# Value-sum copies moved to VectorE, the gate's relu to GpSimd as a maximum, and the call orders set anew

### What is the reference?

```
logits = (x @ wr)                        # 16 heads x 4 nodes; top 2 -> tk_idx, tk_w
for n in range(4):                       # per node: own positions, own rotation, own mask
    scores = einsum(q rotated by pos[..., n], k rotated by pos[..., n]) * SCALE
    probs  = softmax(where(causal & member[n], scores, NEG))
    outs.append(probs @ v)
y = (tk_w[..., None] * take(outs, tk_idx)).sum(3);  attn = y @ wo

s = x @ Win + bin_                       # 64 channels
h = relu(s[..., None] * W1 + b1)         # 64 x 16
g = (h * W2).sum(-1) + b2
ffn = g @ Wout + bout
out = x_in + attn + ffn
```

### Which lines change?

Two jobs on other engines, and other orders.

- `keep_yT` (PSUM to `yT`, 128x256, eight a sequence) goes from ScalarE to VectorE as a copy.
- The gate's relu leaves ScalarE. GpSimd forms `max(w1*s, -b1)` in its stead; since relu(w1*s + b1) = max(w1*s, -b1) + b1, the missing `b1` goes through `w2_out` into the output bias once, by eight one-column matmuls in the prologue.
- The call lists of SyncE, TensorE, ScalarE, VectorE and GpSimd are put in other orders; the calls themselves stay, apart from the two moves.

```diff
-            def relu(b, par, c):                                   # ScalarE
-                if c == 0:
-                    act.wait_ge(sT_made, b + 1)
-                    wait(act, out_mm, b)
-                fn(hT[:, c], sT[:, par], ACT.Relu, bias=b1_sb[:, c:c + 1], scale=w1_sb[:, c:c + 1]).then_inc(relu_made, 1)
-            def keep_yT(b, hp, par):                               # ScalarE
-                fn(yT[:, par, hp], p_pt[:, 0:256], ACT.Copy).then_inc(yT_made, 1)
...
+            def keep_yT(b, hp, par):                               # VectorE
+                dve.wait_ge(y_mm, b * HP + hp + 1)
+                if hp == 0:
+                    wait(dve, out_mm, b - 1)
+                nc.vector.tensor_copy(yT[:, par, hp], p_pt[:, 0:256]).then_inc(yT_made, 1)
...
+                ts(minus_b1[:, :], b1_sb[:, :], -1.0, None, ALU.mult)
...
+            def hinge(b, par, c):                                  # GpSimd
+                if c == 0:
+                    pool.wait_ge(sT_made, b + 1)
+                    wait(pool, out_mm, b)
+                    pool.sem_inc(pool_waited, 1)
+                ts(hT[:, c], sT[:, par], w1_sb[:, c:c + 1], minus_b1[:, c:c + 1], ALU.mult, ALU.max).then_inc(relu_made, 1)
...
-                mm(p_pt[:, 0:1], wout_two[0:64, :], b2_sb[0:64, :], start=True, stop=True).then_inc(bias_mm, 1)
...
+                mm(p_pt[:, 0:1], wout_two[0:64, :], b2_sb[0:64, :], start=True, stop=False)
+                for c in range(HC):
+                    last = mm(p_pt[:, 0:1], w2_out[:, c, :], b1_sb[:, c:c + 1], start=False, stop=(c == HC - 1))
+                last.then_inc(bias_mm, 1)
...
                 scale(b, 8, par)                                   # GpSimd's order
-                add_rotated(b, 7, 1)
                 scale(b, 9, par)
+                hinge(b, par, 0)
+                hinge(b, par, 1)
...
+                hinge(b, par, 7)
                 if more:
                     multiply_k(b + 1, 0)
                 scale(b, 10, par)
+                scale(b, 11, par)
...
                 invert0(b, 10)                                     # VectorE's order
-                if not first(b):
-                    add_residual(b - 1, 1 - par)
+                keep_yT(b, 3, par)
+                merge(b, 6, 0)
+                invert0(b, 11)
                 invert1(b, 9)
-                merge(b, 6, 0)
                 weigh1(b, 9, par)
                 combine(b, 9)
```

More of the change, by code:

```diff
@@ L290, in steps @@
             def steps(b, par, more, more2):
+                place(b, 3, par)
+                place(b, 2, par)
+                replicate(b, 3, par)
+                replicate(b, 4, par)
                 if more2:
                     load_ln(b + 2, par)
[L293 to L296, removed]
                 replicate(b, 5, par)
                 place(b, 4, par)
+                place(b, 5, par)
+                place(b, 6, par)
+                place(b, 7, par)
                 replicate(b, 6, par)
-                place(b, 5, par)
                 replicate(b, 7, par)
@@ L304, in steps @@
                     replicate(b + 1, 0, 1 - par)
-                place(b, 7, par)
-                place(b, 6, par)
-                if more:
+                    replicate(b + 1, 1, 1 - par)
                     place(b + 1, 1, 1 - par)
-                    replicate(b + 1, 1, 1 - par)
-                    replicate(b + 1, 2, 1 - par)
                 if not first(b):
@@ L519, in steps @@
                     transpose_probs(b - 1, 13, 6)
+                if more:
+                    positions(b + 1, 1 - par)
+                if not first(b):
                     mix_values(b - 1, 6, 1 - par, 14)
                 scores(b, 0, 2)
-                if more:
-                    positions(b + 1, 1 - par)
                 scores(b, 1, 0)
@@ L535, in steps @@
                 scores(b, 2, 0)
+                if more:
+                    transpose_positions(b + 1)
                 if not first(b):
@@ L538, in steps @@
                 if more:
-                    transpose_positions(b + 1)
+                    turn(b + 1, 0)
+                project_q(b, 4, par)
                 scores(b, 2, 1)
[L541 to L544, removed]
                 scores(b, 2, 2)
                 project_q(b, 5, par)
+                if more:
+                    turn(b + 1, 1)
+                transpose_probs(b, 0, 0)
                 transpose_probs(b, 1, 0)
                 scores(b, 3, 0)
-                if more:
-                    turn(b + 1, 1)
                 mix_values(b, 0, par, 2)
                 scores(b, 3, 1)
-                transpose_probs(b, 2, 1)
+                scores(b, 3, 2)
                 if more:
                     turn(b + 1, 2)
-                scores(b, 3, 2)
+                transpose_probs(b, 2, 1)
+                project_k(b, 3, par)
                 transpose_probs(b, 3, 1)
+                scores(b, 4, 0)
+                mix_values(b, 1, par, 4)
                 if more:
                     turn(b + 1, 3)
-                project_k(b, 3, par)
-                mix_values(b, 1, par, 4)
-                scores(b, 4, 0)
+                project_q(b, 6, par)
                 scores(b, 4, 1)
+                transpose_probs(b, 4, 2)
+                scores(b, 4, 2)
                 if more:
                     values(b + 1, 1 - par)
-                project_q(b, 6, par)
-                transpose_probs(b, 4, 2)
-                scores(b, 4, 2)
                 transpose_probs(b, 5, 2)
+                project_q(b, 7, par)
+                scores(b, 5, 0)
                 if not first(b):
                     project_out(b - 1, 1 - par, 0, more)
[L572 to L575, removed]
                 scores(b, 5, 1)
@@ L578, in steps @@
                     project_out(b - 1, 1 - par, 1, more)
-                transpose_probs(b, 7, 3)
                 scores(b, 5, 2)
+                mix_values(b, 2, par, 6)
+                if not first(b):
+                    project_out(b - 1, 1 - par, 2, more)
+                transpose_probs(b, 6, 3)
                 if more:
                     project_k(b + 1, 0, 1 - par)
[L583 to L587, removed]
                 scores(b, 6, 0)
@@ L590, in steps @@
                     transpose_out(b - 1)
+                transpose_probs(b, 7, 3)
+                if more:
+                    project_q(b + 1, 0, 1 - par)
+                mix_values(b, 3, par, 8)
                 scores(b, 6, 1)
                 transpose_probs(b, 8, 4)
+                if more:
+                    project_q(b + 1, 1, 1 - par)
+                scores(b, 6, 2)
+                transpose_probs(b, 9, 4)
                 if more2:
                     transpose_x(b + 2, par)
-                scores(b, 6, 2)
-                transpose_probs(b, 9, 4)
-                scores(b, 7, 0)
                 if more:
-                    project_q(b + 1, 1, 1 - par)
-                scores(b, 7, 1)
+                    project_k(b + 1, 1, 1 - par)
                 if more2:
                     logits(b + 2, par)
-                if more:
-                    project_k(b + 1, 1, 1 - par)
+                scores(b, 7, 0)
+                scores(b, 7, 1)
             def finish(b, par):
@@ L753, in prologue @@
                 keep_logits(1, 1)
-                act.wait_ge(ffn_step, 2)
             def steps(b, par, more, more2):
+                if not first(b):
+                    exps(b - 1, 15, 0)
                 keep_later(b, 0, 0)
@@ L769, in steps @@
                 keep_later(b, 1, 0)
+                exps(b, 0, 0)
                 if not first(b):
                     keep_probsT(b - 1, 14)
-                exps(b, 0, 0)
                 exps(b, 1, 0)
                 keep_later(b, 1, 1)
+                keep_later(b, 1, 2)
                 exps(b, 0, 1)
-                keep_later(b, 1, 2)
                 if not first(b):
                     keep_probsT(b - 1, 15)
+                if more:
+                    keep_codes(b + 1, 1 - par)
@@ L779, in steps @@
                 keep_k(b, 2)
                 if more:
[L781 to L784, removed]
+                    keep_positions(b + 1)
                 exps(b, 1, 1)
                 if more:
-                    keep_positions(b + 1)
+                    keep_whole(b + 1, 0)
+                keep_later(b, 2, 0)
+                exps(b, 2, 0)
+                exps(b, 3, 0)
@@ L788, in steps @@
+                exps(b, 2, 1)
                 keep_later(b, 2, 1)
-                exps(b, 2, 0)
+                keep_later(b, 2, 2)
+                keep_probsT(b, 0)
                 if more:
[L791 to L795, removed]
+                    keep_whole(b + 1, 1)
+                    absolutes(b + 1, 1 - par, 0)
                 keep_probsT(b, 1)
@@ L797, in steps @@
                 exps(b, 3, 1)
+                if more:
+                    slot_exps(b + 1)
                 keep_later(b, 3, 0)
```

(231 more changed lines are left out.)

63 lines of the change are left out of this document (21 added, 42 removed).

### What does the profiler show before the change?

One profiled execution on the slowest core, in us unless ns is written; L12 is line 12 of the kernel. 1 busy time (PEld: TensorE's weight loads), 2 busy tenths in 40 slices (PEclk: granted clock), 3 DMA queues, 4 the chain that ended last, 5 costly groups with the idle time before them and its releaser, 6 DMA issues.

```text
span 2548.2 us, 66719 instructions
## 1 busy us (share of the span) xinstructions
PE 2300.0 (90%) x17506; PEld 1451.3 (57%) x17506; DVE 2021.2 (79%) x5446; ACT 2242.0 (88%) x6755; POOL 1749.0 (69%) x1803
## 2 busy tenths in 40 slices
PE   1789899998999989999898999989999898999997
PEld 0456566555565556556555665555556565666555
DVE  4778788887887978788887888878778887888875
ACT  1699899898998989999898998989989898999995
POOL 1667677676776767777676776767767666777773
PEclk9899999999999999999999999999999999999998
DMA  3322222222222222222222222322222222222220
GB/s 108 71 64 63 66 67 58 63 64 62 67 68 53 67 59 67 68 63 57 66 60 68 67 64 51 73 60 67 61 62 60 65 67 67 61 65 60 69 63 16
DMA packets 85058, 162.24 MB, mean 64 GB/s; under 512 B 21457, under 2 KB 47441, under 8 KB 84657
## 3 DMA queue, kind: packets, MB, share of 16 engines
q1 hardware_dynamic: 84656, 157.56, 26.8%
HBM read 14.87 MB, written 4.19 MB: 7 GB/s over the span
## 4 chain that ended last, share of the span: by engine, by line
PE 55%; ACT 18%; issue 12%; DVE 9%; POOL 1%; DVEq 1%; ACTq 0%; POOLq 0%
PE p_sum L430 12%; PE p_alt L430 11%; PE p_pt L458 6%; PE p_pt L447 6%; PE p_qk L398 3%; PE p_misc L473 3%; PE p_qk L399 3%; ACT cs L682 2%; PE p_sum L438 2%; DVE merged L1015 2%; ACT hT L688 2%; PE p_alt L438 2%; ACT cs L681 2%; DVE probs L1052 2%; ACT later L695 2%
## 5 line engine op out<-in xcount | busy, mean ns | idle before, releaser
L1341 POOL TENSOR_SCALAR scaled<-exp,recip,wslot 128x128 f32<-128x128 f32 (+1 forms) x1024 | 505.0, 503 | 676.8 <-DVE recip L1031 676.8
L1323 POOL TENSOR_TENSOR prod_k<-k_sb,pair_cs 128x1024 f32<-128x1024 f32 x256 | 605.6, 2366 | 35.5 <-DMA pair_cs<-cs 35.2
L1023 DVE TENSOR_REDUCE neg_max<-merged 128x4 f32<-128x1024 f32 (+1 forms) x512 | 474.1, 942 | 2.2
L430 PE MATMUL p_sum<-rot 64*128 64x256 f32 (+1 forms) x2048 | 427.6, 497 | 0.0
L430 PE MATMUL p_alt<-rot 64*128 64x512 f32 (+1 forms) x2048 | 415.3, 484 | 0.0
L1004 DVE TENSOR_TENSOR prod_q<-p_qk,pair_cs 128x1024 f32<-128x1024 f32 x256 | 311.9, 1219 | 45.6 <-PE p_qk L399 42.5
L1332 POOL TENSOR_TENSOR rot<-prod_q 128x512 f32<-128x512 f32 x256 | 326.1, 1274 | 23.7 <-DVE prod_q L1004 18.0
L1332 POOL TENSOR_TENSOR rot<-prod_k 128x512 f32<-128x512 f32 x256 | 326.3, 1275 | 18.7
L458 PE MATMUL p_pt<-probsT,v_sb 128*64 128x256 f32 (+1 forms) x2048 | 228.3, 345 | 119.2 <-ACT probsT L719 90.9
L447 PE MATMUL p_pt<-cst,probs 128*128 128x128 f32 x1536 | 269.9, 285 | 42.2 <-DVE probs L1052 28.4
L719 ACT ACTIVATE probsT<-p_pt 128x384 f32<-128x384 f32 x512 | 247.0, 482 | 63.4 <-PE p_pt L447 62.4
(11 more groups left out here) (144 smaller groups left out, 5010.8 us busy)
## 6 DMA issues: line engine op xcount, KB each, us to landing
pair_cs<-cs SPq DMA_DIRECT2D x1024, 128.0 KB, 2.3
code_pair<-code SPq DMA_DIRECT2D x512, 8.0 KB
x_ln<-in_L_attn_x_dram SPq DMA_DIRECT2D x32, 128.0 KB, 2.1
x_out<-in_L_attn_x_dram SPq DMA_DIRECT2D x32, 128.0 KB, 2.1
out_dram<-x_out SPq DMA_DIRECT2D x32, 128.0 KB, 2.2
wq_sb<-in_L_attn_wq_dram SPq DMA_DIRECT2D x1, 512.0 KB, 7.8
wo_sb<-in_L_attn_wo_dram SPq DMA_DIRECT2D x1, 512.0 KB, 5.4
cst<-shape_constants SPq DMA_DIRECT2D x1, 384.0 KB, 3.6
```

The source lines that it names most:

```text
L430: mm(to, q, key, start=(factor is code_pair), stop=False)
L1023: nc.vector.tensor_reduce(neg_max[:, m, to], merged[:, m, cols].rearrange("p (a j) -> p a j", a=4), AX.X, ALU.max, negate=True).then_inc(m ...
L1323: tt(prod_k[:, :, :].rearrange("p c (s i) -> p c s i", s=2), k_sb[:, kv % 2].rearrange("p c (o i) -> p c o i", o=1).broadcast_to([128, 2, ...
L1341: ts(scaled[:, r, cols], exp0[:, r, cols], recip0[:, r, n:n + 1], wslot[:, par, n, g, 0:1], ALU.mult, ALU.mult).then_inc(scaled_made, 1)
```

### How fast was the old version?

| | before |
|---|---|
| time, median of 3 runs | 2552.8 us (2548.55 to 2553.84) |
| profiled execution, its own time | 2549.95 us |
| its span | 2548.2 us |
| TensorE matmul busy | 2300.0 us (90%) |
| ScalarE busy | 2242.0 us (88%) |
| VectorE busy | 2021.2 us (79%) |
| GpSimd busy | 1749.0 us (69%) |
| granted TensorE clock, mean | 0.982 of full speed |

### What happened to the run time?

New time over old: 1.1004, so slower.

The kernel after takes 2808.1 us (median of 4 runs, 2800.4 to 2812.4) against 2552.2 us before (median of 4): a ratio of 1.1004, 95% interval 1.0979 to 1.1029. It is 256 us slower, 8.0 us for each of the 32 sequences; 55 us faster was forecast. The profiled execution spans 2810.6 us.

A forecast was written before the change was run, and what follows sets the result against it. The prediction took TensorE as the nearest limit, busy 2248.5 of 2420 us in the steady stretch, with 171 us idle to win from. It summed 2553 - 55 = about 2498 us, range 2440 to 2565 us.

The forecast's parts named there:

- a maximum at 555 ns: GpSimd gains 256 maxima at about 555 ns, 142 us, going to about 1860 us, still below TensorE.
- the other side: GpSimd's 4.4 us block delays head 10's scaling and VectorE; 3 us per sequence reach TensorE: about 2594 us; slower: 0.20.
- the 55 us: TensorE loses roughly a third of its 171 us of idle time, as ScalarE's copies come sooner behind their transposes.
- slower as a whole: Whole kernel slower than before: chance 0.20, against 0.72 for faster by over 0.2% and 0.08 for within 0.2%.
- ScalarE stops being the second limit: Relu and copies leaving ScalarE take off 232.7 us, some 10% of its work, so it no longer stands next to TensorE.

### Why was the prediction wrong?

**The outcome.** The change lost 256 us (2552.2 to 2808.1 us) for two causes that add. The larger is the price of the maximum on GpSimd: with a multiply in its place, nothing else changed, the kernel took 2657.6 us, 151 us less. The other is VectorE's new order, which sets the layer norm and a slot selection beside GpSimd's work, where they last until GpSimd's instruction ends: with these two calls moved away from most of that work, the kernel took 2707.4 us, 101 us less. With both edits it took 2563.7 us, 244 us less, and still 0.5 to 0.9% more than before.

**The term that was mis-sized.** The prediction priced a maximum at 555 ns, from the scaling on the same engine with the same operand shapes, 142 us in all. It measured 1218 ns, 308 us. The shape and the kinds of operands were the same; the second operation was not, and replacing it by a multiply brought 561 ns. The row gave the price of two multiplies, and the prediction took it for the price of the instruction. In the forecast sum this work cost nothing at all, because GpSimd and VectorE would stay less busy than TensorE over the whole stretch. They did stay so (2026 and 2196 us against TensorE's 2334 of 2680 us), and the time was lost all the same: what counts is that the block stands ahead of one call that VectorE, and then TensorE, waits for.

**The path was right.** The prediction named the other side: eight maxima in one block ahead of the scaling of head 10, with VectorE's in-order list waiting there. That is what the trace shows: a block of 9.6 us, VectorE idle for 3.85 us ahead of the combination of head 10, TensorE idle for 3.1 us behind it. The 3 us a sequence that this rival let reach TensorE were thus about right, though with a block put at 4.4 us. Its 2594 us fell short because it still counted the 55 us as won and had neither the slower clock nor the stretch of VectorE's calls; and slower as a whole had a chance of 0.20. With the maxima alone put into the kernel before, its other orders unchanged, the time was 2744.6 us, and VectorE waited 201.9 us for the scaled slot, against 14.3 us before.

**TensorE lost clock on top.** The prediction counted idle time only. With the multiply in place of the maximum, the span of the profiled execution fell by 156 us: 91 us of matmul busy time (2388.6 to 2297.7 us for the same 17522 matmuls; mean granted clock 0.950 to 0.985) and only 65 us of idle time. After an idle time of 3.1 us four matmuls took 1.92 us, at a granted clock of 0.50, that took 1.02 us ten microseconds earlier.

**What the prediction didn't look at.** It took the reordered calls to keep their durations. The layer norm went from 376 to 1790 ns, the selection from 282 to 1737 ns; in one sequence the layer norm's two calls lasted 3.75 us, to the end of GpSimd's key products, and TensorE waited 2.0 us for the merge behind them. Together the two groups kept VectorE busy for 168 us, against 30 us before. The Trainium skill, "SBUF — State Buffer", section "Who interferes with whom", says that VectorE and GpSimd share a pair of SBUF ports which one of them holds for a whole instruction, that VectorE needs it with two SBUF inputs, against a GpSimd instruction that reads SBUF, or in a two-port mode of one-input instructions, and that the other side then blocks. The trace agrees in when the calls end: the layer norm (one SBUF input, a tensor-scalar) and the selection (two) ended 0.08 and 0.15 us after GpSimd's instruction, and the combination of the two slots, which reads one operand in PSUM, stayed at 347 ns. That the layer norm ran in such a mode, no run shows.

**The gain that didn't come.** "ScalarE stops being the second limit" was right: TensorE's waits for the transposed probabilities fell from 90.9 to 20.5 us in the run with both losses cut down. The 55 us did not follow. In that run TensorE's idle time was 266 us (2560.3 - 2294.6), before it was 248 us (2548.2 - 2300.0). Other waits had come: transposes waited 72.2 us for the value-sum copies in VectorE's longer list, against 12.8 us for ScalarE's before, and 43.3 us more for nothing that the profile shows, against 0.7 us; and 22.4 us went to merged scores for `p_sum`, against 2.6 us. So a maximum at the forecast price would not have saved the forecast: with a 561 ns multiply in its place, and over half of the stretch gone, nothing was won. That the copies' move lost the time by itself is not shown: with the copies back on ScalarE in the new orders the kernel took 2814.9 us, no better.

**What stays open.** The 15 us left in the run with both edits aren't divided, and some stretch was still in it: a layer-norm call took 1155 ns there, against 376 before. How much of the 101 us is stretch, and how much came from the moved calls' own short times leaving their old places, wasn't separated. The new orders of TensorE, ScalarE and SyncE were never taken back by themselves. With the relus back on ScalarE, at places chosen for this run, the new orders took 2739.9 us; how much of that is stretch and how much the chosen places, beside which GpSimd waited 126 us for key copies, wasn't separated either. Why a maximum takes 2.2 times a multiply isn't shown.

### What carries over to other kernels?

Take a price from a row with the same operation, not only the same engine, shape and operand kinds; where there is none, work out what the change does at twice the price, and if that block stands ahead of something another engine's list waits for, let it weigh in the chances. When VectorE's calls are reordered, look at what GpSimd does at that moment: instructions that read two SBUF operands, or a tensor-scalar between SBUF tiles, belong where GpSimd is waiting for VectorE. Compare total busy times to find the limit, but not to call a job free: it costs where another engine waits behind it. And a wait of TensorE can cost more than its length: here the matmuls behind one of 3.1 us ran at the lower clock.

### What did the runs show of the hardware?

- GpSimd, 128x256 f32 with two per-partition scalars: multiply and multiply 561 ns, multiply and maximum 1218 ns (1212 to 1228 over 256 calls).
- VectorE beside GpSimd: a layer-norm call of 0.34 us took up to 2.51 us and ended 0.08 us after GpSimd's instruction; a selection of 0.28 us took up to 2.37 us and ended 0.15 us after it.
- TensorE, idle for 3.09 us from 1509.5 us on: granted clock 0.50 from 1511.7 to 1518.4 us, four matmuls 1.92 us instead of 1.02; over 1498 to 1508 us, busy throughout, the granted clock was 1.00.
